# Rows of q and k laid out by DMA, masked key tiles first, and an f32 lora in the last pair of a causal attention and MoE-lora layer

## The edit

Three things are changed, and the strings of `ORDER` with them.

- For pairs from the third on (`SPREAD = 2`) stage T is gone. q and k of the pair, stored with the heads innermost, are turned once in f32 (Q: four transposes, and two for the shift row), split into three bf16 parts afterwards, and written by DMA to the slots they belong in in DRAM (`slots`); four further DMAs read them back into `qa` and `ka`. Constant slots are written once. SyncE runs these DMAs and the stores of results in an order of its own (D and O).
- In each group of heads the round with the causal mask comes first and no longer last.
- In the last pair's tail, the lora product is done in f32: the product with the one-hot row of the expert is laid out four times, turned by two f32 transposes, and each of four matmuls of 32 rows uses its own quarter. The last matmuls are reordered, and the filler matmuls of the head (W) follow 16 steps in place of 9.

```diff
-        self.first, self.last = k == 0, k == p
+        self.first, self.last, self.masked = k == 0, k == p, k == 0
+        k = k - 1 if k else p
         self.kts = (2 * k, 2 * k + 1)
-        self.q_from = (0, P if self.last else 0)
+        self.q_from = (0, P if self.masked else 0)
...
 NTS = 4
+SPREAD = 2
 ASSIST = 4
...
-        "00011FFWWTWWW1TTTFBSSWWWSTSWTSSTSVVTSBSSSFVSFVSSSTVVFSSSTSVVSTSVSTSSVFBFSSVSSTVSTVTVSSSESVESSVSS"
...
+        "0W0WW101WFWWWWWFWTTWT1TWWWWFWBSSSTSTSTSVSTVFSBSSSFSQVVSFSQSSSFSVVFSSSVVSFSSVVVVQBSFSSSQSSVVSESSV"
...
+    "SP":
+        "DDDDDDDDDDDDOODDDDDDOOOOO",
...
+        flat = parts[:, :, :, :, :].rearrange("p k x s d -> p (k x s d)")
+        tparts, shifts = flat[:, 0:12 * P].rearrange("p (m k t) -> p m k t", m=3, k=2), flat[0:H, 12 * P:14 * P]
+        slots = nc.dram_tensor("slots", (2, 8, P, 2 * P), BF16, kind="Internal").ap()
...
+        uq, uqT, lora_q = y[:, :, :], xnT_[:, 0, :], oa[:, 0, 0:F]
...
+        def first_part(engine, i):
+            if i == SPREAD:
+                engine.wait_ge(turned.sem, turned.last(i - 1))
+            else:
+                engine.wait_ge(part1_out, 2 * 16 * (i - SPREAD))
+                wait_g(engine, i - 1, "rest")
+            engine.wait_ge(qp.sem, qp.at(i - SPREAD, "qk"))
+            to, m = tparts[:, 0, :, :].rearrange("p k t -> p (k t)"), bench[0][:, :]
+            (engine.copy if engine is nc.scalar else engine.tensor_copy)(to, m).then_inc(part1, 1)
...
+            def spread(i):
+                n = i - SPREAD
+                sp.wait_ge(part1, n + 1)
+                if n:
+                    sp.wait_ge(rows_in, 4 * 16 * n)
+                for k, to in enumerate((slice(0, 3), slice(0, 7, 3))):
+                    sp.dma_start(slots[k, to].rearrange("s r t -> r s t"),
+                                 tparts[:, 0, k, :].unsqueeze(1).to_broadcast([P, 3, 2 * P])).then_inc(part1_out, 16)
+                yield
+                wait_g(sp, i, "part3")
+                for k, to in enumerate((slice(3, 6, 2), slice(1, 6, 4))):
+                    sp.dma_start(slots[k, to].rearrange("s r t -> r s t"),
+                                 tparts[:, 1, k, :].unsqueeze(1).to_broadcast([P, 2, 2 * P])).then_inc(rest_out, 16)
+                for k, to in enumerate((6, 2)):
+                    sp.dma_start(slots[k, to], tparts[:, 2, k, :]).then_inc(rest_out, 16)
+                wait_g(sp, i, "s")
+                sp.dma_start(slots[0, SHIFT, 0:H], shifts[:, :]).then_inc(rest_out, 16)
+                yield
+                sp.wait_ge(part1_out, 2 * 16 * (n + 1))
+                sp.wait_ge(rest_out, 5 * 16 * (n + 1))
+                for k, rows in enumerate((qa, ka)):
+                    for odd in range(2):
+                        sp.dma_start(rows[HR * odd:HR * (odd + 1), :, 2 * i * P:(2 * i + 2) * P],
+                                     slots[k].rearrange("s (d q a) t -> a (s d) q t", q=PAIRS, a=2)[odd])\
+                          .then_inc(rows_in, 16)
+                yield
+            def results():
+                for j in range(NP - 1):
+                    sp.wait_ge(ed.sem, ed.at(j, "out"))
+                    sp.dma_start(out[2 * j:2 * j + 2].rearrange("t p d -> p t d"), out_s[:, :, :]).then_inc(stored, 16)
+                    if j == 2:
+                        for k in range(4):
+                            sp.dma_start(lora_q[E * R * k:E * R * (k + 1), :], lora_b).then_inc(lora_in, 16)
+                    yield
+            go_through(ORDER["SP"], {"D": chain(spread, SPREAD, NP), "O": results()})
...
         def g_act(i):
             act = nc.scalar
-            act.wait_ge(gd.sem, gd.at(i, "qk"))
-            if i < ASSIST:
+            wait_g(act, i, "qk")
+            if i < SPREAD:
                 if i == 0:
                     act.wait_ge(slots_set, 1)
                 else:
                     act.wait_ge(turned.sem, turned.last(i - 1))
-                act.copy(*copy_of(i, "part1")).then_inc(copies_act.sem, 1)
+                act.copy(*copy_of("part1")).then_inc(copies.sem, 1)
             if i:
-                act.wait_ge(gd.sem, gd.at(i - 1, "norms"))
+                wait_g(act, i - 1, "norms")
             act.activation(sq[:, :, :], qk[:, :, :, :, :].rearrange("p k t h d -> p (k t h) d"), ACT.Square)\
                .then_inc(squared, 1)
             yield
-            if i < ASSIST:
-                wait_copy(act, i, "part1")
+            if i < SPREAD:
+                act.wait_ge(copies.sem, copies.at(i, "part1"))
                 for name in ("k1", "q1"):
-                    act.copy(*copy_of(i, name)).then_inc(copies_act.sem, 1)
+                    act.copy(*copy_of(name)).then_inc(copies.sem, 1)
                 yield
-                act.wait_ge(gd.sem, gd.at(i, "part2"))
+                wait_g(act, i, "part2")
                 for name in ("k2", "q2"):
-                    act.copy(*copy_of(i, name)).then_inc(copies_act.sem, 1)
+                    act.copy(*copy_of(name)).then_inc(copies.sem, 1)
+                yield
+            elif i < ASSIST:
+                first_part(act, i)
...
+        def q_pe(i):
+            pe = nc.tensor
+            m = take(0)
+            emptied[0] = (qd.sem, qd.at(i - SPREAD, "rest"))
+            wait_g(pe, i, "qk")
+            for k in range(2):
+                for t in range(2):
+                    mm = pe.transpose(m[:, (2 * k + t) * P:(2 * k + t + 1) * P],
+                                      qk[:, k, t, :, :].rearrange("p h d -> p (h d)"), ident[:, :])
+            mm.then_inc(qp.sem, 1)
+            yield
+            m = take(0)
+            emptied[0] = (qd.sem, qd.at(i - SPREAD, "s"))
+            wait_g(pe, i, "own")
+            for t in range(2):
+                mm = pe.transpose(m[0:H, t * P:(t + 1) * P], own[:, t, :], ident[:, :])
+            mm.then_inc(qp.sem, 1)
+            yield
...
         def warm_head():
-            for name in "rc rs qk prod rest part2 kmax c0 red".split():
-                nc.tensor.wait_ge(gd.sem, gd.at(0, name))
-                warm(4, mixed[0])
-                yield
+            for steps, names in ((fd[0], "xb xnT qkb"), (gd, "rc rs qk prod rest own part2 floor inverse u turn c3 row")):
+                for name in names.split():
+                    nc.tensor.wait_ge(steps.sem, steps.at(0, name))
+                    warm(4, mixed[0])
+                    yield
...
             halves = [m[:, 0:2 * P] for m in hidden_banks]
             for f in range(FC):
                 pe.matmul(halves[f], wi_s[:, hidden[f]], hT[:, :], start=True, stop=False)
-            for name in ("hot", "u1", "ur"):
-                after(name)
-                warm(2, s3)
-            after("u3")
-            for k in range(2):
-                for t in range(2):
-                    mm = pe.transpose(s0.bitcast(BF16)[:, (2 * k + t) * P:(2 * k + t + 1) * P], us[:, t, k, :],
-                                      ident_b[:, :])
+            after("hot")
+            warm(2, s3)
+            after("um")
+            for t in range(2):
+                mm = pe.transpose(s0[:, t * P:(t + 1) * P], uq[:, t, :], ident[:, :])
             done(mm)
             warm(3, s3)
             after("umT")
+            pe.wait_ge(lora_in, 4 * 16)
             for f in range(FC):
-                for k in range(2):
-                    mm = pe.matmul(halves[f], lora_s[:, k, hidden[f]], umT[:, k, :], start=False, stop=k == 1)
-                if f % 2:
+                rows = slice(E * R * f, E * R * (f + 1))
+                mm = pe.matmul(halves[f], lora_q[rows, hidden[f]], uqT[rows, :], start=False, stop=True)
+            done(mm)
+            outs = (s1, s2)
+            for f, t in ((0, 0), (0, 1), (1, 0), (1, 1), (2, 0), (3, 0), (2, 1), (3, 1)):
+                if f < 2 and t == 0:
+                    after(f"h{f}")
+                elif t == 0:
+                    pe.wait_ge(ta.sem, ta.at(0, f"h{f}"))
+                mm = pe.matmul(outs[t][:, 0:P], hid[:, f, t * P:(t + 1) * P], wff_s[:, f, :],
+                               start=(f == 0), stop=(f == FC - 1), skip_group_check=True)
+                if f == FC - 1:
                     done(mm)
-            for f in range(FC):
-                if f < 2:
-                    after(f"h{f}")
-                else:
-                    pe.wait_ge(ta.sem, ta.at(0, f"h{f}"))
-                for t, m in enumerate((s1, s2)):
-                    mm = pe.matmul(m[:, 0:P], hid[:, f, t * P:(t + 1) * P], wff_s[:, f, :],
-                                   start=(f == 0), stop=(f == FC - 1), skip_group_check=True)
-                    if f == FC - 1:
-                        done(mm)
...
-                    if r.last:
+                    if r.masked:
...
+        def spread_dve(i, done, after):
+            v, n = nc.vector, i - SPREAD
+            left = rest[:, :, :, :].rearrange("p k x d -> p (k x d)")
```

(104 more changed lines are left out.)

108 lines of the change are left out of this document (55 added, 53 removed).

## What the kernel has to compute

```
x  = x + layernorm(attention(layernorm(x)))
x  = x + layernorm(ffn(layernorm(x)))

attention: q, k, v = x @ W.T + b, 16 heads of 8; rope on q and k
           softmax(q k^T / sqrt(8), causal) @ v, then @ Wo.T + bo
ffn:       top1 = argmax(x @ gate_W.T + gate_b)            # 8 experts
           base = x @ wi_W.T + wi_b                        # 512 wide
           out  = relu(base + lora_A[top1], lora_B[top1] applied to x) @ wo_W.T + wo_b
                                                           # lora of rank 4 per expert
```

## The kernel as it stood

| | |
|---|---|
| median of 3 runs | 359.65 us (358.42 to 359.72) |
| profiled execution, its own time | 359.6 us |
| its span (first to last instruction) | 357.8 us |
| PE (TensorE) busy | 327.5 us, 92% |
| ACT (ScalarE) busy | 281.9 us, 79% |
| DVE (VectorE) busy | 224.1 us, 63% |
| POOL (GpSimd) busy | 68.4 us, 19% |
| mean granted TensorE clock | 0.989 |
| DMA, mean over the span | 12 GB/s, 4.30 MB |

### Profiler output for the unedited kernel

How to read it: one execution, slowest core, us unless ns; L and a number is a source line. 1 busy time by engine, 2 the same in 40 slices (tenths; PEclk the granted TensorE clock), 3 DMA queues, 4 the chain that set the end, 5 groups by cost and what they waited for, 6 DMA issues and landing times.

```text
span 357.8 us, 10397 instructions
## 1 busy us (share of the span) xinstructions
PE 327.5 (92%) x4309; PEld 188.1 (53%) x4309; DVE 224.1 (63%) x780; ACT 281.9 (79%) x329; POOL 68.4 (19%) x115
## 2 busy tenths in 40 slices
PE   5787598899999899999999999999999999999883
PEld 3465354444565455554565555565556556556452
DVE  5888887987885684755367868446325434633463
ACT  1219779999878798989979889999899998998200
POOL 7101522224121130122102200102202202110210
PEclk9999879999999999999999999999999999999999
DMA  7200000000000000000000000000000000000000
GB/s 204 76 3 0 3 2 3 4 2 3 2 2 16 4 2 2 3 16 4 3 14 3 4 3 2 2 2 18 2 3 16 4 2 0 17 2 2 17 0 16
DMA packets 4262, 4.30 MB, mean 12 GB/s; under 512 B 784, under 2 KB 3216, under 8 KB 4208
## 3 DMA queue, kind: packets, MB, share of 16 engines
q1 hardware_dynamic: 4208, 3.55, 3.5%
HBM read 2.50 MB, written 1.05 MB: 10 GB/s over the span
## 4 chain that ended last, share of the span: by engine, by line
PE 63%; DVE 10%; issue 5%; ACT 2%; POOL 1%; DVEq 1%; POOLq 0%; ACTq 0%
PE mixed L664 29%; PE scores L645 15%; PE bench L508 4%; PE bench L499 4%; PE bench L439 2%; ACT probs L370 2%; PE bench L501 2%; PE bench L473 1%; PE bench L483 1%; PE bench L414 1%; PE bench L462 1%; PE bench L468 1%; PE bench L478 1%; DVE st L1044 1%; PE bench L489 1%
## 5 line engine op out<-in xcount | busy, mean ns | idle before, releaser
L370 ACT ACTIVATE probs<-scores 128x1024 f32<-128x1024 f32 (+1 forms) x288 | 258.6, 986 | 28.3 <-PE scores L645 25.3
L664 PE MATMUL mixed<-probs,va 128*18 128x256 f32 (+1 forms) x2304 | 138.5, 371 | 0.8 <-POOL probs L739 0.3
L645 PE MATMUL scores<-qa,ka 64*128 64x256 bf16 (+1 forms) x1152 | 84.2, 267 | 5.4 <-issue 3.8
L664 PEld LDWEIGHTS mixed<-probs,va 128*18 128x18 f32 x2304 | 57.6, 97 | 56.2 <-issue 15.5
L739 POOL TENSOR_SCALAR_AFFINE_SELECT probs<-probs 128x512 f32<-128x512 f32 x64 | 42.0, 672 | 162.7 <-ACT probs L370 162.6
L645 PEld LDWEIGHTS scores<-qa,ka 64*128 64x128 bf16 x1152 | 43.0, 94 | 45.6 <-issue 20.3
L697 POOL TENSOR_TENSOR rs<-ve,half 128x2 f32<-128x2 f32 x21 | 15.0, 715 | 96.4 <-DVE ve L1049 96.4
L1105 DVE TENSOR_SCALAR hid<-bench,wib_s 128x256 f32<-128x256 f32 x28 | 12.2, 478 | 23.5 <-PE bench L501 23.5
L439 PE MATMUL bench<-ident_b,parts 128*128 128x128 bf16 x224 | 17.4, 220 | 3.1 <-DVE qa L898 1.0
L517 PE MATMUL mixed<-rm_rows,ident_b 128*128 128x256 bf16 x92 | 15.8, 331 | 3.4 <-POOL future L714 2.4
L499 PE MATMUL bench<-hT,wi_s 128*128 128x256 f32 x56 | 18.1, 405 | 0.0
(11 more groups left out here) (184 smaller groups left out, 338.8 us busy)
## 6 DMA issues: line engine op xcount, KB each, us to landing
xs<-x SPq DMA_DIRECT2D x4, 256.0 KB, 5.6
y<-out_s SPq DMA_DIRECT2D x7, 128.0 KB, 1.9
bias_s<-bias SPq DMA_DIRECT2D x1, 340.0 KB, 4.1
wi_s<-wi SPq DMA_DIRECT2D x1, 256.0 KB, 4.6
wff_s<-wo_ff SPq DMA_DIRECT2D x1, 256.0 KB, 4.3
wqkv_s<-wqkv SPq DMA_DIRECT2D x1, 192.0 KB, 2.7
oa<-lora_b SPq DMA_DIRECT2D x3, 64.0 KB, 4.0
y<-out_s SPq DMA_DIRECT2D x2, 64.0 KB, 1.6
```

Source lines behind the costliest of these rows:

```text
L370: act.activation(probs[n % NB][:, :, 0:used], scores[n % RING][:, :, 0:used], ACT.Exp, scale=SCALE)\
L645: mm = pe.matmul(scores[n % RING][:, bank, col:col + w], ka[lo:lo + HR, pair, kt * P:(kt + 1) * P], qa[lo:lo + HR, pair, q:q + w], start=T ...
L664: mm = pe.matmul(mixed[r.bank][32 * hd:32 * hd + GV, r.q_from[j]:r.q_from[j] + w], va[:, kt, r.g, hd, :], probs[n % NB][:, bank, col:col + w],
```

## On the chip

Run time went down by 3.1%.

| | before | after |
|---|---|---|
| median | 359.03 us (358.35 to 359.72, 4 runs) | 347.72 us (347.37 to 348.53, 4 runs) |
| ratio after to before, 95% interval | | 0.9687 (0.9661 to 0.9713) |
| span of the profiled execution | 357.8 us | 346.8 us |
| first score matmul | 30.7 us | 29.5 us |
| start of the last copy of attention's output (VectorE, `oa`) | 335.37 us | 324.94 us |

A forecast was written before the change was run, and what follows sets the result against it. The prediction took TensorE to bound the kernel from 60 to 330 us, with ScalarE full only from 60 to 90. Gains of 7 + 1 + 1.1 + 1 + 1 = 11 us gave 348.5 us, range 342 to 355.

The forecast's parts named there:

- TensorE bounds the body, and its removed work is worth 7 us: From 60 to 330 us: fewer transposes for pairs from the third on, net 1.2 us for six pairs, 7 us.
- ScalarE's relief adds 1 us: Two pairs, where ScalarE is full: four copies and two row evacuations less each, 1 us beyond TensorE's share.
- The mask off the end gives 1.1 us: End of the body: GpSimd's 1.50 us mask leaves the chain, last exponential and matmuls about 0.5 us wider; net 1.1 us.
- The tail gives 1 us: Tail: bf16 part steps and index cast drop out, four f32 lora matmuls replace eight in bf16; net 1 us.
- The longer filler in the head may lift the clock: Head's filler may lift the granted clock of 0.83 from 40 to 60 us: 1 us of a possible 3.
- The rows' way through DRAM has room and loads no engine: About three transfers in series per pair fit, as a pair of tiles is consumed no faster than every 15 us at first.
- The strongest way to the other side: Third and fourth pair's rows late, TensorE still for 7 us twice, clock falls: 363 us; slower overall was given 0.07.

## Review

### Why the prediction was right, and where its reasons were not

The forecast of 348.5 us met 347.7. The main cause of the 11.3 us: the new layout (q and k turned once in f32, their parts put in place by DMA) takes 7.8 us of transposes off a TensorE that is busy 96% of the body, the stretch from the first score to the last attention output, and 8 us of work off ScalarE (272.4 to 264.2 us in the body), and the order of the stages was laid out anew so that this time could be used. The relief alone does not do it, and with one part of it put back the new order loses 5.4 or 10.6 of its 11.3 us. With 5.2 us of f32 transposes put back into the changed kernel it took 352.7 us, 5.4 more; with 7.4 us of copies put back on ScalarE it took 358.0 us, 10.6 more. With 5.2 us of transposes, and most of the copies of two pairs on ScalarE, cut from the kernel before in its old order, it took 357.2 us, 2.2 us less than before. That the sum came within 1 us of the time is in part luck, as several of its terms have no such price of their own.

- TensorE bounds the body, and its removed work is worth 7 us. Right in size: the busy time of the transposes fell from 17.4 to 9.6 us after the first 29 us, the body became 9.3 us shorter, and 5.2 us of work put back in the changed kernel cost 5.4 us, with some 1.2 us either way. TensorE's work in the body fell by 10.7 us in all, 2.1 us of it filler matmuls that the forecast did not count. But this was argued from the busy share alone, and that argument fails on the old order: half the transposes left out there saved 5.2 us of TensorE's work and 1.6 us of time (ratio 0.9956, 0.993 to 0.9982), as TensorE's idle time in the body rose from 11.9 to 14.4 us. A busy share of 98% says that work added will cost; it doesn't say that work taken away will pay.
- ScalarE's relief adds 1 us. This term does not stand on its own. Alone it could not be measured, since with ScalarE's copies cut alone two fills of GpSimd put the first score off from 30.7 to 36.5 us; together with the transposes, in the old order, it bought nothing that shows beside them (2.2 us against 1.6), as ScalarE only waited longer for scores, 8.2 us in place of 3.2 between 30 and 90 us. In the new order the same work put back, twelve copies and 7.4 us, cost 10.6 us, of which 6.1 us in the body is TensorE taking longer over the same matmuls after its clock had fallen.
- The mask off the end gives 1.1 us. At the end itself it is about half of that: from the last exponential to the output's copy it is 1.2 us in place of 2.1, with the last two exponentials 0.4 us longer together, so the net is 0.5 us (the forecast's own 1.50 less 0.5 is 1.0, not 1.1). But to take this as the worth of the masked tiles first was wrong, since it moves the rounds of all 32 groups. In the old order the masked tiles first cost 8 us (366.7 us, ratio 1.0226, 1.0202 to 1.0249), and in the new one masked tiles last cost 12 us (360.0 us). These two runs change how well order and work fit (in the second one VectorE waits 6.0 us for a root that stands behind two masks in GpSimd's order), and what the mask's place is worth with the best order for each stays open.
- The tail gives 1 us. Measured 0.6 us to the first relu (13.86 us in place of 14.42) and 0.2 us more to the final store's issue, 0.8 in all. The four f32 lora matmuls run side by side: they start within 0.02 us of one another, and all are over after 0.7 us. The Trainium skill, "TensorEngine Tiling (Array Packing)", section Performance Considerations, says that a contraction of 32 allows row tiling by four; the trace agrees.
- The longer filler in the head may lift the clock, which was 0.83 from 40 to 60 us, 1 us. There it did not pay: from 40 to 50 us the granted clock was 0.66 and is 0.99, but from 30 to 40 it was 1.00 and is 0.67; the dip has moved and not gone. In the head it did lift it: four projection matmuls that took 2.07 us at 15.7 us take 1.13, and four that took 2.08 at 19.4 take 1.04. The means of the two profiled executions, 0.989 before and 0.981 after, hide this, as the first shows 1.00 where the matmuls took twice as long; in 18 of 19 executions of the kernel before on another chip the mean was 0.965 to 0.972. What this gave in time stays open: the first score came at 29.5 us in place of 30.7, but with the old head it came at 29.5 and 29.4 as well, in the runs with half of the later transposes left out and with the masked tiles first. So the term of 1 us is not shown.
- The rows' way through DRAM has room and loads no engine. There is room, but only about 2.6 us of it: in the changed kernel the third pair's rows land near 60 us and are used from 62.6. With 1 MB more of transfers ahead of each pair's rows the kernel took 354.6 us, 6.9 more: TensorE stood still from 62.0 to 64.5 us and its granted clock was 0.53 from 68 to 70. The strongest way to the other side, rows that come late in the early pairs and a clock that falls, was the real risk, and its mechanism is what that run shows.

So the time was right as a sum and less so as a set of independent terms. What stays open is how the 9.3 us of the body divide between relief and order: no run had the new layout in the old order, as the stages differ, and none had TensorE's and ScalarE's work both put back.

### What to carry to other kernels

When every engine follows a fixed order, a part of a change has no price of its own: measure it by putting the work back into the new kernel and by taking it out of the old one, and expect the two to differ (here 5.4 and 1.6 us for the same 5.2). Work taken off a full engine can become a wait where the order does not change with it. In such a kernel also a transfer that "loads no engine" has a deadline; find the first use in the earliest, shortest stage and compare it with the landing, before counting it as free. And read a mean granted clock beside the length of the same matmuls: here 1.00 stood over matmuls at half speed.

### What the runs showed of the hardware

- A short stand of TensorE costs more than its length. 7.4 us of copies put back on ScalarE made TensorE wait twice, 6.6 us in all, and cost 10.6 us: the granted clock was 0.55 from 50 to 60 us, after the wait that ended at 49.5, and 0.66 from 70 to 80, where the second one lay, and the same 3,939 matmuls of the body were busy 288.2 us in place of 282.1. Rows made late by 1 MB of transfers gave 2.6 us of waiting until 64.5 us, and a granted clock of 0.62 from 66 to 68 us and 0.53 from 68 to 70.
- GpSimd's fills hold up VectorE. Two fills of 128x4096 bf16, 3.5 us each, behind GpSimd's fills of `va`, stretched four VectorE normalisations (128x128, f32) from 3.30 to 10.17 us, one of them alone to 9.6, although the two engines share no data there. The Trainium skill, "GPSIMD Engine Reference", section 1. Specifications, says that GpSimd's SBUF interfaces are shared with VectorE and contend with some of its instructions; the trace agrees. The same zeros written by DMA left the first score at 30.5 us.
- The busy time of a small matmul depends on how many stand in a row. 24 f32 transposes in six rows of four cost 3.94 us, 0.164 each; 72, in six rows of twelve, cost 9.18, 0.128 each. 64 bf16 transposes in rows of eight cost 4.96 us, 0.078 each; by that price 96 of them would cost 7.4 us, but leaving 96 out, so that rows of four remained, saved 5.2: a row of eight takes 0.62 us and one of four 0.40.
